# Feed-forward norm of a local transformer: half of its input read from SBUF instead of through an identity product

### What is the reference?

```python
def shift_tokens(t):
    a, s = jnp.split(t, 2, -1)
    s = jnp.pad(s, ((0, 0), (1, 0), (0, 0)))[:, :-1]
    return jnp.concatenate([a, s], -1)
...
def ffn_layer(x, g, bln, W1, b1, W2, b2):
    mu = x.mean(-1, keepdims=True)
    var = ((x - mu) ** 2).mean(-1, keepdims=True)
    xn = (x - mu) / jnp.sqrt(var + 1e-05) * g + bln
    hg = xn @ W1 + b1
    a, gate = jnp.split(hg, 2, -1)
    return a * jax.nn.gelu(gate, approximate=False) @ W2 + b2
...
for i in range(DEPTH):
    x = attn_layer(shift_tokens(x), Wqkv[i], q_scale[i], k_scale[i], Wo[i]) + x
    x = ffn_layer(shift_tokens(x), ln_g[i], ln_b[i], W1[i], b1[i], W2[i], b2[i]) + x
```

### What was edited?

The identity product goes. Statistics are taken by two instructions, one on the unshifted half in SBUF (`z1`), behind a drain and ahead of the wait for TensorE, and one on the shifted half in PSUM; the aggregate joins both. The normalise is two instructions in the same way. The carried row is added by two products of 32 columns, with 64 rows by 32 columns of the carry matrix as weights. In the first tile of a layer the shift product is made in two parts of 32 columns.

```diff
-        st = sb("st", [P, 2, 6])
+        st = sb("st", [P, 2, 2, 6])
...
                 pe.wait_ge(S.z1_ready, n + 1)
-                pe.matmul(ps[:, f_bank(n), P:P + HALF], core.ident[:], z1[:, t, 0:HALF], start=True, stop=True)
-                last = pe.matmul(ps[:, f_bank(n), P + HALF:2 * P], core.t.step[:], z1[:, t, HALF:D], start=True, stop=(t == 0))
                 if t:
-                    last = pe.matmul(ps[:, f_bank(n), P + HALF:2 * P], core.t.carry[:], z1[:, t - 1, HALF:D], start=False, stop=True)
+                    pe.matmul(ps[:, f_bank(n), P + HALF:2 * P], core.t.step[:], z1[:, t, HALF:D], start=True, stop=True)
+                    for at in (HALF, HALF + 32):
+                        last = pe.matmul(ps[0:32, f_bank(n), P + at:P + at + 32], core.t.carry[HALF:P, 0:32], z1[HALF:P, t - 1, at:at + 32], start=False, stop=True, skip_group_check=True)
+                else:
+                    for at in (HALF, HALF + 32):
+                        last = pe.matmul(ps[:, f_bank(n), P + at:P + at + 32], core.t.step[:], z1[:, t, at:at + 32], start=True, stop=True)
                 last.then_inc(S.f_shifted, 1)
...
+                dve.drain()
+                dve.bn_stats(st[:, n % 2, 0], z1[:, place(n)[1], 0:HALF])
                 dve.wait_ge(S.f_shifted, n + 1)
-                dve.bn_stats(st[:, n % 2], ps[:, f_bank(n), P:2 * P])
+                dve.bn_stats(st[:, n % 2, 1], ps[:, f_bank(n), P + HALF:2 * P])
                 dve.drain()
-                dve.bn_aggr(mv[:, n % 2], st[:, n % 2])
+                dve.bn_aggr(mv[:, n % 2], st[:, n % 2].rearrange("p a s -> p (a s)"))
...
-                dve.tensor_scalar(nrm[:, n % 2], ps[:, f_bank(n), P:2 * P], mv[:, n % 2, 0:1], sd[:, n % 2, 2:3], ALU.subtract, ALU.mult).then_inc(S.nrm_ready, 1)
+                dve.tensor_scalar(nrm[:, n % 2, 0:HALF], z1[:, place(n)[1], 0:HALF], mv[:, n % 2, 0:1], sd[:, n % 2, 2:3], ALU.subtract, ALU.mult)
+                dve.tensor_scalar(nrm[:, n % 2, HALF:D], ps[:, f_bank(n), P + HALF:2 * P], mv[:, n % 2, 0:1], sd[:, n % 2, 2:3], ALU.subtract, ALU.mult).then_inc(S.nrm_ready, 1)
```

### What did one profiled run look like?

The page is one execution under the profiler, slowest core; times in us unless marked ns, Lnnn a source line. Parts: engine busy times, 40 slices in busy tenths (PEclk is TensorE's granted clock), DMA queues, the critical chain, the costliest instruction groups (busy, mean ns, idle before and its releaser), DMA issues.

```text
span 712.3 us, 20915 instructions; the slowest of 8 cores (695.3 to 712.3 us)
## 1 busy us (share of the span) xinstructions
PE 665.6 (93%) x8808; PEld 496.3 (70%) x8826; DVE 470.6 (66%) x1040; ACT 375.1 (53%) x729; POOL 220.7 (31%) x208
## 2 busy tenths in 40 slices
PE   6898999999988998999899999999999999999884
PEld 4344554789874664444478888888888888888774
DVE  4465456545545447553568888888888888888864
ACT  4655344443414234235345677766667766666563
POOL 3201111000001005122175445455544555644510
PEclk9999888888888999999999999999999999999999
DMA  8980000000000000000011222332332322321110
GB/s 246 325 287 0 0 1 0 2 1 1 1 1 1 0 1 2 0 2 1 0 24 32 63 57 49 84 81 66 85 85 65 88 80 66 91 54 41 32 32 12
DMA packets 12765, 36.67 MB, mean 51 GB/s; under 512 B 2432, under 2 KB 2944, under 8 KB 12288
## 3 DMA queue, kind: packets, MB, share of 16 engines
q1 hardware_dynamic: 12672, 35.34, 17.5%
HBM read 26.48 MB, written 0.20 MB: 37 GB/s over the span
## 4 chain that ended last, share of the span: by engine, by line
PE 54%; issue 15%; DVE 13%; ACT 6%; DVEq 5%; POOL 4%; POOLq 2%; ACTq 0%
PE ps L1791 6%; PE ps L1905 4%; PE ps L1882 4%; PE ps L1801 3%; PE ps L1364 3%; PE ps L901 2%; PE ps L948 2%; PE ps L1892 2%; PE ps L1947 2%; DVEq L2253 2%; PE ps L1386 2%; PE ps L1855 2%; DVE lt_qa L2269 2%; DVE lt_qb L2272 2%; PE ps L923 1%
## 5 line engine op out<-in xcount | busy, mean ns | idle before, releaser
L1735 POOL TENSOR_TENSOR lt_qb<-lt_qa,lt_qb 128x1024 f32<-128x1024 f32 x36 | 85.1, 2365 | 110.6 <-DVE lt_qb L2272 110.6
L195 POOL TENSOR_SCALAR x<-x,shift 128x128 f32<-128x128 f32 x24 | 17.1, 726 | 237.7 <-DVE mv L132 237.7
L1740 POOL TENSOR_TENSOR lt_rot<-lt_qb,lt_rr 128x1024 f32<-128x1024 f32 x36 | 68.5, 1904 | 39.6 <-ACT lt_rr L324 37.2
L1791 PE MATMUL ps<-w_layer,lt_xT 128*128 128x128 f32 x576 | 75.9, 281 | 0.3 <-issue 0.2
L118 PE MATMUL ps<-xnT,tables 128*128 128x512 f32 (+4 forms) x182 | 68.6, 505 | 4.5 <-DVE mv L132 4.4
L1791 PEld LDWEIGHTS ps<-w_layer,lt_xT 128*128 128x128 f32 x576 | 68.6, 192 | 4.4 <-issue 1.3
L2269 DVE TENSOR_TENSOR lt_qa<-ps,lt_rope 128x1024 f32<-128x1024 f32 x36 | 43.9, 1221 | 27.4 <-ACT lt_sq L2084 27.4
L2084 ACT ACTIVATE lt_sq<-ps 128x1024 f32<-128x1024 f32 x36 | 36.9, 1026 | 39.0 <-PE ps L1791 38.9
L118 PEld LDWEIGHTS ps<-xnT,tables 128*128 128x128 f32 x182 | 30.4, 200 | 27.2 <-issue 14.2
L2272 DVE TENSOR_TENSOR lt_qb<-ps,lt_rope 128x512 f32<-128x512 f32 x72 | 46.0, 681 | 0.0
L2252 DVE TENSOR_REDUCE lt_ss<-lt_sq 128x16 f32<-128x1024 f32 x36 | 43.5, 1209 | 0.0
(11 more groups left out here) (301 smaller groups left out, 1501.7 us busy)
## 6 DMA issues: line engine op xcount, KB each, us to landing
w_layer<-in_layers SPq DMA_DIRECT2D x18, 512.0 KB, 4.7
lt_vals<-lt_vals SPq DMA_DIRECT2D x36, 128.0 KB, 2.4
lt_vals<-lt_vals SPq DMA_DIRECT2D x60, 64.0 KB, 2.4
w_layer<-in_layers SPq DMA_DIRECT2D x6, 576.0 KB, 5.0
w_sublayer<-in_weights SPq DMA_DIRECT2D x1, 3076.0 KB, 30.0
w_sublayer<-in_weights SPq DMA_DIRECT2D x1, 2560.0 KB, 20.8
w_layer<-in_layers SPq DMA_DIRECT2D x6, 384.0 KB, 4.1
tables<-in_tables SPq DMA_DIRECT2D x1, 1779.0 KB, 13.0
```

Of the source, the lines that this page charges most:

```text
L1735: pool.tensor_tensor(qb[:, c], qa[:, c], qb[:, c], ALU.add)
L1740: pool.tensor_tensor(rot[:, c].rearrange(heads, c=HD), qb[:, c].rearrange(heads, c=HD), rr[:, c].unsqueeze(2).broadcast_to([P, HEADS, HD]) ...
L1791: last = pe.matmul(ps[:, qk_bank(n, c) + half, at:at + P], turned_input(n), weights(n).qkv[:, a * BANK + at:a * BANK + at + P], start=True ...
```

### How long did it take before?

| what | value |
|---|---|
| time, median of 3 runs | 712.99 us (712.93 to 713.28) |
| the profiled execution's own time | 713.5 us |
| its span, slowest core | 712.3 us |
| TensorE matmul busy | 665.6 us, 93% of the span |
| VectorE busy | 470.6 us, 66% |
| ScalarE busy | 375.1 us, 53% |
| GpSimd busy | 220.7 us, 31% |

### Did it help?

The edit cost 2.8% of the run time.

The changed kernel takes 734.45 us, against 713.4 us for the kernel before in the same series of ten runs: a ratio of 1.0285 with a 95% interval of 1.0229 to 1.0342. The forecast was 719.5 us, at most 723.5.

A forecast was written before the change was run, and what follows sets the result against it. Bound: a TensorE-VectorE loop whose chain runs on VectorE from residual add to down product. 0.4 us a step over about 17 steps, 6.8 us, less 0.3 us: 713.0 + 6.5 = 719.5 us, range 714.5 to 723.5.

The forecast's parts named there:

- The bound: Loop of about 18.6 us a step, with VectorE's 10.1 us from residual add to down product on the chain.
- The gain on TensorE: TensorE's products: 0.2 to 0.4 us saved, mostly on 12 of 18 steps, beside VectorE's stretch, only lengthening TensorE's wait.
- The two added instructions: On VectorE's chain, statistics with drain 0.2 us more, normalise in halves 0.2 us: 0.4 us a step, 6.8 us in all.
- The step that failed: VectorE's half read from SBUF may collide with GpSimd's rotation, costing another 0.2 us a step, outside the sum.
- The last steps: In the last two steps, where statistics wait for the shift, 0.3 us or so is given back.

### Why the direction of the prediction was right and its size was wrong

**The cause.** A step of the loop grew by 1.35 us, and 0.92 us of that, nearly seven tenths, come from one instruction: VectorE's normalise of the unshifted half, which reads SBUF and writes SBUF, does not finish while GpSimd's rotation of the queries, started 0.6 to 1.0 us ahead of it, is running. It takes 1.25 us in the median (0.96 to 1.31 in 16 of 18 steps) and ends 0.05 us after the rotation; in the last two steps, where GpSimd rotates no more, it takes 0.31 us. With the normalise changed alone the kernel took 1.0286 times the time before, against 1.0285 for the whole change, and the instruction grew to 1.52 us, as it started earlier and ended at the same event. Read from PSUM, the same half took 0.34 us beside the same rotation. With the rotation made to wait for it, it took 0.315 us. Where GpSimd's 0.45 us bias addition started 0.01 us ahead of it, it took 0.49 us.

The Trainium skill states this as a rule, in "SBUF — State Buffer", section "Who interferes with whom": VectorE and GpSimd share a pair of SBUF ports as an exclusive lock, `tensor_scalar` can enter a mode that takes the shared ports too, whoever issues first keeps the pair for the whole instruction, and the other fully blocks. The traces agree: 1.25 us with the rotation first, 0.315 us with the normalise first. The Trainium skill adds in "VectorE: DVE Perf Modes", section "What auto-detection actually checks", that for this mode the source and the destination must both lie in SBUF. The half from PSUM, at 0.34 us, agrees with that too.

**The bound.** The prediction said that the loop is bound by VectorE from the residual add to the hidden product, so that VectorE's added time lengthens the step one for one. That held: this stretch of the chain grew by 1.35 us and the step by the same, 18.57 to 19.92 us. The fifteen regular steps are 19.8 us longer, on every core. The stretch to the next residual add, with one more long normalise in it, is 1.8 us longer on the two cores at the full clock that are compared; it differs by over 1 us between the cores of one kernel, so what that normalise costs there cannot be read exactly. The last two steps are 0.2 us shorter on them, which makes up the difference of the spans.

**The gain on TensorE.** The prediction said that time taken off TensorE lies beside VectorE's stretch and is worth nothing in the loop. That held as far as it was tested: with only the normalise changed, and all products as before, the step was 19.9 us like that of the whole change. With the narrow products alone, the identity product kept, it stayed at 18.56 us in the undisturbed steps. The identity product was not removed by itself.

**The two added instructions.** The prediction put the statistics with their drain at 0.2 us and the split normalise at 0.2 us, 0.4 us a step. With VectorE's part alone and both halves read from PSUM the step was 19.0 us, 0.43 over before; the statistics were 0.24 us of it and the second normalise 0.19 us. This was the whole of the forecast sum, and on its own it would have been right: a span of 702.0 us against 695.3, 6.7 us for the 6.5 forecast. Part of this is luck: the 0.34 us for half a normalise had no working, and a straight line between one column (154 ns) and 128 columns (410 ns), by which the prediction priced the statistics, gives 0.28 us.

**The step that failed.** The prediction named a collision of the SBUF read with GpSimd, and put it outside the sum, at 0.2 us a step and without a working. It is 0.92 us a step (19.92 less the 19.00 of the same two instructions read from PSUM), and the spans of these two kernels on a core at the full clock, 716.8 and 702.0 us, lie 14.8 us apart. The trace of the kernel before had what was needed (core 0):

```profile
577.60 1.90 POOL L1740 TENSOR_TENSOR lt_rot<-lt_qb,lt_rr 128x1024 f32<-128x1024 f32 x1 [0.20 <-issue]
...
577.97 0.41 DVE L2337 TENSOR_SCALAR lt_nrm<-ps,lt_mv,lt_sd 128x128 f32<-128x128 f32 x1 [0.54 <-ACT lt_sd L324]
```

The rotation runs until 579.50, and the normalise starts inside it. An estimate from these rows: if the normalise waits for the end of the rotation, the price is what is left of the rotation, 1.5 us, less the 0.3 us that the work takes; with the statistics 0.27 us longer, 0.9 us is what remains. The prediction had no such wait: it took a small addition for what is a wait until the other engine's instruction ends.

**What the statistics cost in the changed kernel.** Almost nothing, and this is why costs do not add here: whatever delays the start of the normalise only shortens its wait for the rotation. The normalise alone made steps of 19.9 us, and so did normalise, statistics and products together. Without the statistics the SBUF read costs more, 1.16 of the 1.35 us, and the second normalise the other 0.19.

**The last steps.** The forecast gave back 0.3 us in the last two steps, where the statistics wait for the shifted tile. That held: from the last residual add but one to the end of the span it is 17.39 to 17.55 us on the eight cores before and 17.05 to 17.20 after. In all the kernels that keep the identity product it is 17.4 to 17.9 us, and in the two without it 17.0 to 17.2, so there the time that this product took does count.

### What carries over to other kernels?

Before a VectorE `tensor_scalar` like this one is moved from a PSUM source to SBUF source and SBUF destination, lay its place in the timeline over GpSimd's instructions: here it lost the rest of the GpSimd instruction that ran when it started, 0.9 us for 0.31 us of work. A read from PSUM through a product that TensorE has time for can be the cheaper one. And a synchronisation that turns the order round only pays if the other engine's work has slack: holding the rotation back cured the instruction and gave back 0.25 of the 1.35 us a step.

### What did the runs show of the hardware that was not expected?

- Statistics read from SBUF are not held. With GpSimd's 2.36 us addition running from 448.30 to 450.66 us, the new statistics instruction ran from 450.15 to 450.38 (core 4):

```profile
448.30 2.36 POOL L1735 TENSOR_TENSOR lt_qb<-lt_qa,lt_qb 128x1024 f32<-128x1024 f32 x1 [1.02 <-DVE lt_qb L2275]
...
450.15 0.23 DVE L2326 BATCH_NORM_STATS2 lt_st<-lt_z 128x6 f32<-128x64 f32 x1
```

  It took 227 to 230 ns in all 18 steps, in 16 of them beside this addition. So it is not the SBUF source by itself that makes VectorE wait.
- Where the first half runs free, 64 columns from SBUF take 0.31 us, against 0.34 from PSUM: the gain of the source is 0.03 us an instruction, and its loss behind the rotation 0.9 us.
- The three kernels with the identity product and the narrow products, 36 matmuls more in TensorE's queue, showed waits of TensorE for no other engine, up to 2.2 us at a time, mostly from the fifth step on, 7.5 to 13.6 us in all over the local transformer. They showed with and without the split statistics. On all cores of the other five kernels there was one such wait, of 0.4 us. Counted in the trace by TensorE's own instructions, matmuls and weight loads together, they lie 768 apart to within one, or two or three times that, while a step of these kernels has 772 such instructions in the mean and a step of the others 768. So the waits follow the count of instructions and not the place in the step: 768 is three times 256, and four instructions more a step move the points at which they can fall through the step. That points to the way in which instructions reach the engine, not to the narrow products; no run tried another length, so the cause stays open.
